# The second half of the q and k rotation on GpSimd: first stage of a two-layer kernel

## The chip, the cores and the metric

The kernel runs on one core of one Trainium2 chip, as one program in one launch. The metric is the time that the device takes for one execution, in microseconds. The engines are TensorE (PE), VectorE (DVE), ScalarE (ACT), GpSimd (POOL) and SyncE (SP), which issues most of the DMAs.

## The reference

Two layers of a small network run one after the other on 4096 tokens (2 sequences of 2048) of 256 features. Only the start of the first layer's attention is touched: the tokens are normalised, projected to q, k and v, and q and k are rotated by position:

```
def apply_rotary(x, emb):
    x1, x2 = (x[..., ::2], x[..., 1::2])
    sin, cos = (emb[..., ::2], emb[..., 1::2])
    return jnp.concatenate([x1 * cos - x2 * sin, x1 * sin + x2 * cos], axis=-1)
...
qkv = x @ qkv_w.T + qkv_b
q, k, v = jnp.split(qkv, 3, axis=-1)
...
scores = jnp.einsum('bhtd,bhsd->bhts', q, k) / math.sqrt(hd)
```

There are 16 heads of 16 features. The first half of each rotated head is x1 cos - x2 sin, the second half x1 sin + x2 cos. After the attention come an output projection, two groups of experts, a second layer with a gated recurrence, an MLP and a soft mixture of experts.

## The kernel before

The program is a sequence of stages; a barrier of all engines lies between the stages. The first is `phase_qkv`, the only one that the diff touches. It works on 32 tiles of 128 tokens, in N = 8 groups of GT = 4 tiles, the last index t below. Each engine has its own instruction stream in the order in which it is written, and the streams are tied by semaphores that count finished instructions.

For one group t the work goes round the engines like this. SyncE loads the tokens. VectorE computes mean and variance (`measure`, L301; `gather_stats`, L308; `add_eps`, L312). GpSimd turns them into scale and shift (`root`, L391 to L394). ScalarE applies them (`apply`, L451). TensorE transposes the tiles (`turn`, L416), ScalarE copies them out of PSUM (`keep`, L459), and TensorE multiplies with the weights (`project`, L426), one tile at a time into one of three PSUM buffers. VectorE adds the bias to each tile (`add_bias`, L320 for q and k into `qk_raw`, L322 for v), and then rotates the whole group of four tiles, q and k together, with six operations on 128x1024 elements: `cosines` (L329), `sines` (L332) and `subtract` (L336) give the first half, `second_sines` (L341), `second_cosines` (L344) and `add` (L348) the second half. The products read `qk_raw` with a step of two elements.

VectorE's order is written out by hand (L354 to L379): in round t stand the four biases of group t, with the statistics of group t + 2 and the rotation of group t - 1 between them. The semaphores `first_half` and `second_half` count three operations per group each. `qk_raw` has two buffers, so the first bias of a group must wait until the group two before it has been rotated:

```
def add_bias(t, i):
    v.wait_ge(projected, t * GT + i + 1)
    if t >= 2 and i == 0:
        v.wait_ge(first_half, 3 * (t - 1))
        v.wait_ge(second_half, 3 * (t - 1))
```

TensorE's order is: two projections of group t, the transposes of group t + 1, the other two projections. GpSimd has nothing in this stage but the eight roots. TensorE takes a PSUM buffer for a projection only when VectorE has added the bias of the tile three before.

Of the kernel before, what the change touches and what calls it, by code (L numbers as in the profile page):

```python
# [11 lines left out]
ALU = mybir.AluOpType  # L12
# [176 lines left out]
GT = 4  # L189
# [4 lines left out]
def flat(x):  # L194
    return x.rearrange("q a c -> q (a c)")
# [33 lines left out]
def phase_qkv(nc, sems, x, qkv_w, qkv_b, rope, qk_sb, v_sb, ident):  # L229
# [5 lines left out]
    N = NT // GT  # L235
    PAIRS = 3
    BN = 2 * GT + 1
    with Phase(nc, "qkv", sems) as ph:
# [15 lines left out]
        qk_raw = ph.sb("qk_raw", [P, 2, GT, H2, HE, 2])  # L254
        prod = ph.sb("prod", [P, 4, GT, H2, HE])
# [4 lines left out]
        consts_in = ph.sem("consts_in")  # L260
# [10 lines left out]
        biased = ph.sem("biased")  # L271
        first_half = ph.sem("first_half")
        second_half = ph.sem("second_half")
        block = ph.block()

        @block.sync
        def _(sp):
            def load(t):
                if t >= 2:
                    sp.wait_ge(applied, GT * (t - 1))  # L280
                sp.dma_start(x_in[:, t % 2, :, :], x[t * GP:(t + 1) * GP, :].rearrange("(n q) c -> q n c", q=P)).then_inc(x_landed[t % 2], 16)

            sp.dma_start(w_in[:, :, :], qkv_w.rearrange("(c p) d -> p c d", p=P)).then_inc(w_in_landed, 16)
            load(0)
            sp.dma_start(bias[:, :], row_broadcast(qkv_b)).then_inc(consts_in, 16)
            sp.dma_start(rope_sb[:, :, :, :], rope).then_inc(consts_in, 16)
            for t in range(1, N):
                load(t)

        def rotary(t, which):  # L290
            return rope_sb[:, which, t * GT:(t + 1) * GT, :].unsqueeze(2).to_broadcast([P, GT, H2, HE])

        def rotated(t, half):
            return qk_sb[:, t * GT:(t + 1) * GT, :].rearrange("q n (h e) -> q n h e", h=H2)[:, :, :, half * HE:(half + 1) * HE]

        @block.vector
        def _(v):
            def measure(t):
                v.wait_ge(x_landed[t % 2], 16 * (t // 2 + 1))
                for i in range(GT):  # L300
                    v.bn_stats(stats[:, t % 2, i, :], x_in[:, t % 2, i, :]).then_inc(norm, 1)  # L301

            def gather_stats(t):
                v.wait_ge(norm, BN * t + GT)
                if t >= 2:
                    v.wait_ge(roots, 3 * (t - 1))
                for i in range(GT):
                    v.bn_aggr(mv[:, t % 2, i, :], stats[:, t % 2, i, :]).then_inc(norm, 1)  # L308

            def add_eps(t):  # L310
                v.wait_ge(norm, BN * t + 2 * GT)
                v.tensor_scalar(veps[:, t % 2, :], mv[:, t % 2, :, 1], EPS, None, ALU.add).then_inc(norm, 1)  # L312
# [6 lines that stand above are left out]
                ps = ps_q[(t * GT + i) % PAIRS]  # L319
                v.tensor_tensor(qk_raw[:, t % 2, i, :, :, :].rearrange("q h d e -> q (h d e)"),  # L320
                                ps[:, 0:2 * D], bias[:, 0:2 * D], ALU.add).then_inc(biased, 1)
                v.tensor_tensor(flat(v_sb[:, t * GT + i:t * GT + i + 1, :]), ps[:, 2 * D:C3],  # L322
                                bias[:, 2 * D:C3], ALU.add).then_inc(biased, 1)

            def cosines(t):
                v.wait_ge(biased, 2 * GT * (t + 1))
                if t:
                    v.wait_ge(first_half, 3 * t)
                v.tensor_tensor(prod[:, 0, :, :, :], qk_raw[:, t % 2, :, :, :, 0], rotary(t, 0), ALU.mult).then_inc(first_half, 1)  # L329

            def sines(t):
                v.tensor_tensor(prod[:, 1, :, :, :], qk_raw[:, t % 2, :, :, :, 1], rotary(t, 1), ALU.mult).then_inc(first_half, 1)  # L332

            def subtract(t):
                v.wait_ge(first_half, 3 * t + 2)
                v.tensor_tensor(rotated(t, 0), prod[:, 0, :, :, :], prod[:, 1, :, :, :], ALU.subtract).then_inc(first_half, 1)  # L336

            def second_sines(t):
                if t:
                    v.wait_ge(second_half, 3 * t)  # L340
                v.tensor_tensor(prod[:, 2, :, :, :], qk_raw[:, t % 2, :, :, :, 0], rotary(t, 1), ALU.mult).then_inc(second_half, 1)  # L341

            def second_cosines(t):
                v.tensor_tensor(prod[:, 3, :, :, :], qk_raw[:, t % 2, :, :, :, 1], rotary(t, 0), ALU.mult).then_inc(second_half, 1)  # L344

            def add(t):
                v.wait_ge(second_half, 3 * t + 2)
                v.tensor_tensor(rotated(t, 1), prod[:, 2, :, :, :], prod[:, 3, :, :, :], ALU.add).then_inc(second_half, 1)  # L348
            for t in range(2):
                measure(t)  # L350
                gather_stats(t)
                add_eps(t)
            v.wait_ge(consts_in, 32)
            for t in range(N + 1):  # L354
                if t < N:
                    add_bias(t, 0)
                if t:
                    cosines(t - 1)
                if t + 2 < N:
                    measure(t + 2)  # L360
                if t:
                    sines(t - 1)
                if t < N:
                    add_bias(t, 1)
                if t + 2 < N:
                    gather_stats(t + 2)
                if t:
                    subtract(t - 1)
                    second_sines(t - 1)
                if t < N:  # L370
                    add_bias(t, 2)
                if t + 2 < N:
                    add_eps(t + 2)
                if t:
                    second_cosines(t - 1)
                if t < N:
                    add_bias(t, 3)
                if t:
                    add(t - 1)  # L379

        @block.gpsimd
        def _(pool):
            pool.memset(neg_half[:, :], -0.5).then_inc(set_up, 1)
            pool.memset(neg_one[:, :], -1.0).then_inc(set_up, 1)
            pool.wait_ge(set_up, 2)

            def root(t):
                pool.wait_ge(norm, BN * (t + 1))
                if t >= 2:
                    pool.wait_ge(applied, GT * (t - 1))  # L390
                pool.tensor_tensor(minus[:, t % 2, :], mv[:, t % 2, :, 0], neg_one[:, :], ALU.mult).then_inc(roots, 1)  # L391
                pool.tensor_tensor(rstd[:, t % 2, :], veps[:, t % 2, :], neg_half[:, :], ALU.pow).then_inc(roots, 1)
                pool.wait_ge(roots, 3 * t + 2)
                pool.tensor_tensor(shift[:, t % 2, :], minus[:, t % 2, :], rstd[:, t % 2, :], ALU.mult).then_inc(roots, 1)  # L394

            for t in range(N):
                root(t)

        @block.tensor
        def _(pe):  # L400
# [3127 lines left out]
```

## Time and profile before

| | |
|---|---|
| median of 3 runs | 4198.09 us (4192.57 to 4204.01) |
| the profiled execution | 4192.89 us |
| its span, first to last instruction | 4191.1 us |
| TensorE busy | 3493.6 us, 83% of the span |
| VectorE busy | 2477.3 us, 59% |
| ScalarE busy | 2102.1 us, 50% |
| GpSimd busy | 1171.8 us, 28% |

The rows further down are from this one execution. Times in them are in us from the first instruction, mean durations in ns. A line number (L329) is one of the kernel before. The first stage lies in the first 124.4 us of the span, and the attention follows.

### The profile page before, as it was taken

The page shows a single profiled execution, that of the slowest core. Times are in us where ns is not written, and L with a number is a line of the kernel's source. Part 1 is how long each engine was busy: PE and PEld are TensorE (multiplying, and loading weights), DVE is VectorE, ACT ScalarE, POOL GpSimd, SP SyncE. Part 2 cuts the span into 40 slices and gives each one's busy share as a digit, 9 for nine tenths or more (in the row PEclk, how much of TensorE's full clock was granted, in tenths as well). Part 3 has the DMA queues.
Part 4 walks back from the last instruction along what each step waited for, and adds up shares of the span by engine and source line. Part 5 has one row for each costly group of instructions (what it writes and reads, how often), then busy time and mean ns, then how long its engine had stood idle before and what let it go on. Part 6 is the DMA issues. An engine that isn't in the chain of part 4 may idle for free. (4 is left out here: it accounts for less than half of the span.)

```text
span 4191.1 us, 115443 instructions
## 1 busy us (share of the span) xinstructions
PE 3493.6 (83%) x41173; PEld 1838.9 (44%) x41175; DVE 2477.3 (59%) x5229; ACT 2102.1 (50%) x4024; POOL 1171.8 (28%) x2400
## 2 busy tenths in 40 slices
PE   8699999999999999760888967632779699898999
PEld 5223222222232232250565643522767566544678
DVE  7788888888888888673121257465245433235433
ACT  2488888888888888630343433311600122354332
POOL 1222222222222222026337852701633233110000
PEclk9799999999999999985999988555955699999999
DMA  1000000000000000733475533344722200233353
GB/s 54 6 7 6 6 6 6 7 6 7 6 6 7 6 6 6 262 110 117 159 238 171 164 108 129 119 153 146 257 65 74 80 11 0 101 130 129 116 184 124
DMA packets 274341, 345.03 MB, mean 82 GB/s; under 512 B 36768, under 2 KB 185248, under 8 KB 274208
## 3 DMA queue, kind: packets, MB, share of 16 engines
q1 hardware_dynamic: 237840, 288.88, 21.3%
q0 software_dynamic: 15888, 46.16, 3.5%
q10 hardware_dynamic: 20480, 8.40, 0.7%
q8 instruction: 61, 1.00, 0.1%
q14 instruction: 72, 0.59, 0.0%
HBM read 198.11 MB, written 135.79 MB: 80 GB/s over the span
## 5 line engine op out<-in xcount | busy, mean ns | idle before, releaser
L945 DVE TENSOR_REDUCE att_maxes<-att_ps_m 128x1 f32<-128x512 f32 x2048 | 1308.5, 686 | 231.4 <-PE att_ps_m L789 224.1
L900 ACT ACTIVATE att_prob<-att_ps_s 128x512 f32<-128x512 f32 x2048 | 1105.5, 599 | 223.2 <-PE att_ps_s L799 210.6
L799 PE MATMUL att_ps_s<-att_q_t,att_k_t 99*128 99x512 bf16 x2048 | 687.6, 386 | 8.7 <-ACT att_prob L900 7.9
L810 PE MATMUL att_ps_o<-att_prob,att_v_h 128*32 128x512 f32 x4096 | 546.3, 605 | 0.7 <-ACT att_prob L900 0.7
L787 PE MATMUL att_ps_m<-att_k_t,att_q_t 48*128 48x512 bf16 x1024 | 399.0, 390 | 16.2 <-DVE att_maxes L945 11.5
L789 PE MATMUL att_ps_m<-z_sb 48*128 48x512 bf16 x1024 | 399.5, 390 | 0.0
L787 PEld LDWEIGHTS att_ps_m<-att_k_t,att_q_t 48*128 48x128 bf16 x1024 | 94.6, 92 | 610.3 <-DVE att_maxes L945 510.0
L698 POOL CAST att_max_parts<-att_neg_max 128x4 bf16<-128x4 f32 x128 | 24.7, 193 | 1155.5 <-DVE att_neg_max L952 1155.5
L1573 DVE TENSOR_TENSOR experts_h<-experts_gs,experts_ps_g 128x128 f32<-128x128 f32 x192 | 55.3, 288 | 422.9 <-ACT experts_gs L1554 422.9
L799 PEld LDWEIGHTS att_ps_s<-att_q_t,att_k_t 99*128 99x128 bf16 x2048 | 157.7, 96 | 281.3 <-ACT att_prob L900 134.3
L1526 PE MATMUL experts_ps_g<-w_gu,experts_x_t 128*128 x768 | 219.8, 409 | 36.1 <-issue 18.1
L2676 ACT COPY mlp_o_t<-mlp_ps_ot 128x512 f32<-128x512 f32 x16 | 9.4, 586 | 345.4 <-PE mlp_ps_ot L2626 345.4
L1517 PE MATMUL experts_ps_t<-ident,experts_xs 128*128 128x128 f32 x384 | 75.4, 280 | 120.0 <-DMA experts_xs<-slots_x 120.0
L1526 PEld LDWEIGHTS experts_ps_g<-w_gu,experts_x_t 128*128 128x128 f32 x768 | 132.8, 193 | 87.0 <-issue 76.0
L1352 POOL DMA_INDIRECT slots_x<-z_sb,pos x128 | 128.8, 1006 | 125.5 <-DVE experts_h_t L1577 54.3
L1550 ACT COPY experts_x_t<-experts_ps_t 128x256 f32<-128x256 f32 x192 | 72.3, 377 | 137.8 <-PE experts_ps_t L1517 136.9
L2307 ACT ACTIVATE mix_wide<-mix_tp_in,halves 128x256 f32<-128x256 f32 x128 | 54.8, 498 | 164.3 <-DMA mix_fac_in<-factors 153.4
L1554 ACT ACTIVATE experts_gs<-experts_ps_g 128x128 f32<-128x128 f32 x192 | 53.3, 278 | 163.5 <-PE experts_ps_g L1526 163.5
L810 PEld LDWEIGHTS att_ps_o<-att_prob,att_v_h 128*32 128x32 f32 x4096 | 80.7, 108 | 117.4 <-issue 115.7
L1809 PE MATMUL comb_ps_p<-comb_w_s,comb_h_t 128*128 128x512 f32 (+1 forms) x256 | 103.7, 570 | 27.8 <-ACT comb_h_t L1834 27.8
L3098 PE MATMUL disp_ps_s<-disp_probs,z_sb 128*128 128x512 f32 x256 | 116.9, 600 | 4.8 <-ACT disp_probs L3145 4.8
L2474 PE MATMUL chain_ps_w<-chain_state,chain_w 32*32 32x32 f32 x4096 | 94.0, 244 | 30.4 <-POOL chain_fade L2454 12.5
(359 smaller groups left out, 6375.2 us busy)
## 6 DMA issues: line engine op xcount, KB each, us to landing
xf_t<-logits_t SPq DMA_DIRECT2D x16, 2048.0 KB, 8.5
slots_x<-zeros SPq DMA_DIRECT2D x97, 256.0 KB, 3.2
experts_xs<-slots_x SPq DMA_DIRECT2D x48, 512.0 KB
slots_y<-experts_y SPq DMA_DIRECT2D x48, 512.0 KB
logits_t<-sstat_logit SPq DMA_DIRECT2D x64, 256.0 KB
proj<-comb_pr SPq DMA_DIRECT2D x8, 1600.0 KB
mix_pr<-proj SPq DMA_DIRECT2D x32, 400.0 KB
gram_qk_in<-proj SPq DMA_DIRECT2D x32, 256.0 KB
```

The costliest lines, as they stand in the source:

```text
L787: pe.matmul(ps_m[bank(p, i)][:, :], q_t[0:LEADING, p, tile * P:(tile + 1) * P], k_t[0:LEADING, p, c * W:(c + 1) * W], start=True, stop=Tru ...
L789: pe.matmul(ps_m[bank(p, i + 1)][:, :], q_low[:, p, tile * P:(tile + 1) * P], k_low[:, p, (c + 1) * W:(c + 2) * W], start=True, stop=True) ...
L799: pe.matmul(ps_s[bank(p, i)][:, :], k_t[0:ROWS, p, tile * P:(tile + 1) * P], q_t[0:ROWS, p, chunk * W:(chunk + 1) * W], start=True, stop=T ...
L810: mm = pe.matmul(ps_o[i * VW:(i + 1) * VW, :], v_h[:, p, group * GK + i, :], prob[:, (j * GK + i) % (RING * GK), :], start=(group == 0), s ...
L900: nc.scalar.activation(prob[:, i % (RING * GK), :], ps_s[bank(p, i)][:, :], ACT.Exp, scale=SCALE).then_inc(expd.sem, 1)
L945: v.tensor_reduce(maxes[:, p, tile, c:c + 1], ps_m[bank(p, i)][:, :], X, ALU.max).then_inc(reduced.sem, 1)
L1352: pool.indirect_dma_start(out=slots_x, out_offset=bass.IndirectOffsetOnAxis(ap=pos[:, t, g, r:r + 1], axis=0), in_=xn_sb[:, t, :], in_offs ...
L1517: mm = pe.transpose(ps_t[p % 2][:, k * P:(k + 1) * P], xs[:, p, k * P:(k + 1) * P], ident[:, :])
L1526: mm = pe.matmul(ps_g[p % 2][:, 0:2 * HID], x_t[:, p % 2, k, :], w_gu[:, k, bass.ds(e, 1), :, :].rearrange("q a i h -> q (a i h)"), start= ...
L1809: mm = pe.matmul(ps_p[(t + i) % 3][:, a:b], h_t[:, k, i * P:(i + 1) * P], w_s[:, k, a:b], start=(k == 0), stop=(k == KD - 1))
L2474: mm = pe.matmul(ps_w[32 * s:32 * s + 32, j, 0:32], w[own, p, s, c, :], state[own, c % 2, s, :, :].rearrange("q e d -> q (e d)"), start=Tr ...
L3098: mm = pe.matmul(ps_s[:, k, n * GP:(n + 1) * GP], xf_sb[:, t, k * P:(k + 1) * P], probs[:, t % 2, n * GP:(n + 1) * GP], start=t % ST == 0, ...
```

## The change

The three operations of the second half, unchanged in form, move from VectorE's stream into GpSimd's. In VectorE's rounds they are left out, and the rest keeps its order. On GpSimd `second_sines` gets a wait for all biases of its group. The first two roots stand ahead; then, round by round, come the second sines of group t - 1, the root of group t + 2, the second cosines and the add of group t - 1. A wait for the constants (bias and rotation tables) is added ahead of the rounds.

```diff
@@ -335,17 +335,6 @@
-            def second_sines(t):
-                if t:
-                    v.wait_ge(second_half, 3 * t)
-                v.tensor_tensor(prod[:, 2, :, :, :], qk_raw[:, t % 2, :, :, :, 0], rotary(t, 1), ALU.mult).then_inc(second_half, 1)
-
-            def second_cosines(t):
-                v.tensor_tensor(prod[:, 3, :, :, :], qk_raw[:, t % 2, :, :, :, 1], rotary(t, 0), ALU.mult).then_inc(second_half, 1)
-
-            def add(t):
-                v.wait_ge(second_half, 3 * t + 2)
-                v.tensor_tensor(rotated(t, 1), prod[:, 2, :, :, :], prod[:, 3, :, :, :], ALU.add).then_inc(second_half, 1)
@@ -366,17 +355,12 @@
                 if t:
                     subtract(t - 1)
-                    second_sines(t - 1)
                 if t < N:
                     add_bias(t, 2)
                 if t + 2 < N:
                     add_eps(t + 2)
-                if t:
-                    second_cosines(t - 1)
                 if t < N:
                     add_bias(t, 3)
-                if t:
-                    add(t - 1)
@@ -393,8 +377,30 @@
-            for t in range(N):
-                root(t)
+            def second_sines(t):
+                pool.wait_ge(biased, 2 * GT * (t + 1))
+                if t:
+                    pool.wait_ge(second_half, 3 * t)
+                pool.tensor_tensor(prod[:, 2, :, :, :], qk_raw[:, t % 2, :, :, :, 0], rotary(t, 1), ALU.mult).then_inc(second_half, 1)
+
+            def second_cosines(t):
+                pool.tensor_tensor(prod[:, 3, :, :, :], qk_raw[:, t % 2, :, :, :, 1], rotary(t, 0), ALU.mult).then_inc(second_half, 1)
+
+            def add(t):
+                pool.wait_ge(second_half, 3 * t + 2)
+                pool.tensor_tensor(rotated(t, 1), prod[:, 2, :, :, :], prod[:, 3, :, :, :], ALU.add).then_inc(second_half, 1)
+
+            root(0)
+            root(1)
+            pool.wait_ge(consts_in, 32)
+            for t in range(N + 1):
+                if t:
+                    second_sines(t - 1)
+                if t + 2 < N:
+                    root(t + 2)
+                if t:
+                    second_cosines(t - 1)
+                    add(t - 1)
```

## Rows read from the trace of the kernel before

**Rows 1.** Busy time of each engine in one stretch; length first, counts in brackets.
```profile
48.00:60.00 12.00, 11.41 (x40) 6.83 (x40) 11.87 (x24) 2.76 (x6) 3.09 (x3) 1.00 0.13 44
```

**Rows 2.** Time line of VectorE, groups 1 and 2: start, duration, operation.
```profile
42.68 0.16 DVE L312 TENSOR_SCALAR qkv_veps<-qkv_mv 128x4 f32<-128x4 f32 x1
42.75 1.22 DVE L344 TENSOR_TENSOR qkv_prod<-qkv_qk_raw,qkv_rope 128x1024 f32<-128x1024 f32 x1
...
46.17 0.69 DVE L320 TENSOR_TENSOR qkv_qk_raw<-qkv_ps_q,qkv_bias 128x512 f32<-128x512 f32 x1
...
47.10 1.22 DVE L329 TENSOR_TENSOR qkv_prod<-qkv_qk_raw,qkv_rope 128x1024 f32<-128x1024 f32 x1
48.24 1.40 DVE L301 BATCH_NORM_STATS2 qkv_stats<-qkv_x_in 128x6 f32<-128x256 f32 x4
...
53.00 1.22 DVE L341 TENSOR_TENSOR qkv_prod<-qkv_qk_raw,qkv_rope 128x1024 f32<-128x1024 f32 x1
54.14 0.69 DVE L320 TENSOR_TENSOR qkv_qk_raw<-qkv_ps_q,qkv_bias 128x512 f32<-128x512 f32 x1
...
55.07 0.16 DVE L312 TENSOR_SCALAR qkv_veps<-qkv_mv 128x4 f32<-128x4 f32 x1
```

**Rows 3.** Time lines of TensorE and of ScalarE; brackets: idle before, releaser.
```profile
25.84 10.48 PE L426 MATMUL qkv_ps_q<-qkv_w_t,qkv_xn_t 128*128 128x512 f32 x32
...
37.03 10.49 PE L426 MATMUL qkv_ps_q<-qkv_w_t,qkv_xn_t 128*128 128x512 f32 x32
48.25 1.09 PE L416 MATMUL qkv_ps_t<-ident,qkv_xn 128*128 128x128 f32 x8 [0.74 <-ACT qkv_xn L451]
...
58.52 2.08 ACT L451 ACTIVATE qkv_xn<-qkv_x_in,qkv_shift,qkv_rstd 128x256 f32<-128x256 f32 x4 [8.44 <-POOL qkv_shift L394]
```

**Rows 4.** Time line of GpSimd: two roots.
```profile
29.80 0.20 POOL L391 TENSOR_TENSOR qkv_minus<-qkv_mv,qkv_neg_one 128x4 f32<-128x4 f32 x1 [14.55 <-DVE qkv_veps L312]
...
31.03 0.20 POOL L394 TENSOR_TENSOR qkv_shift<-qkv_minus,qkv_rstd 128x4 f32<-128x4 f32 x1
42.92 1.10 POOL L391 TENSOR_TENSOR qkv_minus<-qkv_mv,qkv_neg_one 128x4 f32<-128x4 f32 x1 [11.69 <-DVE qkv_veps L312]
```

**Rows 5.** GpSimd's instructions by line and form: busy us, mean ns, idle before.
```profile
L2755 POOL TENSOR_TENSOR mlp_base<-mlp_base,mlp_rows 128x1024 f32<-128x1024 f32 x8 | 18.8, 2345 | 0.6
...
L1972 POOL TENSOR_TENSOR gains<-gains,gram_beta 128x2048 f32<-128x2048 f32 x4 | 15.3, 3828 | 0.0
...
L1964 POOL TENSOR_TENSOR decay<-decay,gram_g 128x120 f32<-128x120 f32 x4 | 2.6, 654 | 0.3
```

**Rows 6.** Time line of VectorE: groups 6 and 7, and the last add.
```profile
95.72 0.69 DVE L320 TENSOR_TENSOR qkv_qk_raw<-qkv_ps_q,qkv_bias 128x512 f32<-128x512 f32 x1
...
106.68 0.69 DVE L320 TENSOR_TENSOR qkv_qk_raw<-qkv_ps_q,qkv_bias 128x512 f32<-128x512 f32 x1 [0.34 <-PE qkv_ps_q L426]
...
123.14 1.23 DVE L348 TENSOR_TENSOR qk_sb<-qkv_prod 128x1024 f32<-128x1024 f32 x1
```

**Rows 7.** Time line of VectorE and GpSimd in a later stage.
```profile
3331.65 1.23 DVE L2718 TENSOR_TENSOR mlp_y<-mlp_y,mlp_rows 128x1024 f32<-128x1024 f32 x1
...
3381.74 1.21 DVE L2716 TENSOR_TENSOR mlp_y<-mlp_ps_y,z_sb 128x1024 f32<-128x1024 f32 x1
3381.90 2.36 POOL L2760 TENSOR_TENSOR mlp_xn<-mlp_xn,mlp_rows 128x1024 f32<-128x1024 f32 x1 [1.49 <-DVE mlp_xn L214]
3382.98 2.35 DVE L2718 TENSOR_TENSOR mlp_y<-mlp_y,mlp_rows 128x1024 f32<-128x1024 f32 x1
3384.54 3.01 POOL L2763 TENSOR_TENSOR z_sb<-mlp_xn,mlp_rows 128x1024 f32 x1 [0.29 <-POOL mlp_xn L2760]
3385.37 1.41 DVE L202 BATCH_NORM_STATS2 mlp_stats<-mlp_y 128x6 f32<-128x256 f32 x4
```

**Rows 8.** TensorE early in the stage: time line, and by form in 16.8:23 (mean ns).
```profile
14.29 1.94 PE L416 MATMUL qkv_ps_t<-ident,qkv_xn 128*128 128x128 f32 x8 [3.93 <-ACT qkv_xn L451]
...
L426 PE MATMUL qkv_ps_q<-qkv_w_t,qkv_xn_t 128*128 128x512 f32 x6 | 5.0, 965 | 0.7 <-ACT qkv_xn_t L459 0.7
```

## The prediction

> **What bounds the kernel now.** I read the page's busy shares first, but they are means over many stages, so I went to the busy time of each engine in stretches of the first stage. In a stretch of 12 us in its middle VectorE is busy 11.87 us and TensorE 11.41 us [rows 1]: the two are close, and it takes the order of the work to say which one sets the pace. The time line of VectorE over one group of four tiles shows it without a pause: the bias of tile 0 of group 2 starts at 46.17, the same of group 6 at 95.72 [rows 2, 6], which is 12.39 us a group. TensorE's time line shows it working through the groups early in the stage at 11.19 us each (25.84 to 37.03), and from 48.25 on it waits 0.74 us for ScalarE's normalised tiles at each turn [rows 3]. These come from GpSimd's root, and that from VectorE's variance (L312). So VectorE's 12.39 us set the pace, and TensorE could do 11.19. After the last bias, VectorE ends the stage with the last group's rotation, at 123.14 + 1.23 = 124.37 [rows 6].
>
> **What the diff closes.** It takes three of VectorE's operations per group (L341, L344, L348) and gives them to GpSimd, in this order: second sines of group t-1, root of t+2, second cosines of t-1, add of t-1. Two ties matter. The root waits for the variance of t+2, which VectorE issues after its third bias of group t. And the first bias of group t+1 waits (L318) until GpSimd's add of t-1 has read the buffer that it overwrites. With both, GpSimd stands idle until the variance, and VectorE then stands idle until the add: what was a load of one engine becomes a loop through two. Its length is what I have to work out; A is the start of the first bias of a group.
>
> **Step 1, from A to the variance.** Now 55.07 - 46.17 = 8.90 us, in which the second sines take 54.14 - 53.00 = 1.14 [rows 2]. Without them 7.76.
>
> **Step 2, the root.** It starts 0.24 after the variance (42.68 to 42.92) [rows 2, 4]. Its first operation takes 1.10 there, as L344 of VectorE is just running (42.75 to 43.97), but 0.20 in group 2, where VectorE has nothing of that sort, and the three together then 1.43 (29.80 to 31.23) [rows 4]. After the edit only a bias (from PSUM) follows the variance, so 1.43: the root ends 9.43 after A. What ScalarE and TensorE then do has room: normalising takes 2.08 [rows 3], so the turn can begin about 11.6 after A, while VectorE reads the tile behind it, the third bias of the next group, only 8 us into that group.
>
> **Step 3, price of a big GpSimd operation.** None of this form (128x1024 f32, two inputs, one of them with every second element) is in the trace. The same size with plain inputs takes 2.35 us (2345 ns) as an add and 2.36 as a product [rows 5, 7]; 128x2048 with one input repeated along the row takes 3.83; and 128x120 with steps of 64 bytes takes 0.654 [rows 5]. With 0.20 for a tiny one [rows 4] the last two give, scaled to 1024 elements, (3.83 - 0.20)/2 + 0.20 = 2.0 and (0.654 - 0.20)/116 x 1020 + 0.20 = 4.2 us: these are the bounds. I take 2.35 for all three, because the product's step of 8 bytes is much nearer to 4 than to 64, and the add's inputs are plain.
>
> The Trainium skill (GPSIMD Engine Reference, section 7, pitfalls) says that reads cost about half more once the step exceeds 8 bytes. Our step is 8 bytes exactly, so by that rule the products stay at the plain price and the sum below is unchanged; were the edge one step lower, half more on the two products would be about 3.5 us each and the sum some 17 us higher, an estimate from that page. No row here has a step of 8 bytes over a long row, so this stays a reason for the order of my chances only.
>
> **Step 4, cosines and add.** The cosines start as the root ends. The add waits for both products; such a gap is 0.28 (3384.26 to 3384.54) [rows 7] where VectorE gets in between, and I take 0.2 without that, and 0.03 more until VectorE follows GpSimd (both my estimates). So A of the next group is 7.76 + 0.24 + 1.43 + 2.35 + 0.2 + 2.35 + 0.03 = 14.36 us later, if nothing else gets in the way. Already that is longer than 12.39.
>
> **Step 5, the two engines hold each other.** In a later stage (the time line of 3381 to 3386) an addition of VectorE with two SBUF inputs starts at 3382.98 while GpSimd's product runs (3381.90 to 3384.26), and takes 2.35 instead of 1.23; it ends at 3385.33, 1.07 after GpSimd's end. GpSimd's next operation then takes 3.01 instead of 2.35. VectorE's operation with a PSUM input (1.21) and its statistics (1.41 for four) are not held [rows 7]. The 1.10 above is the same thing in this very stage. So an operation of VectorE with two SBUF inputs and one of GpSimd don't run together. In the new loop GpSimd begins the second sines of the next group right after its add, some 0.13 after A, and is done at A + 2.48. VectorE comes to its cosines at A + 0.93 (47.10 against 46.17 before) and has to wait; it is through at A + 3.55, and goes on at 3.59 instead of 48.24 - 46.17 = 2.07 [rows 2]. The loop is 1.5 us longer: 15.85.
>
> **Step 6, the whole stage.** The group 1 loop is not held, since its second sines are done before VectorE's cosines: variance at 42.68 - 1.13 = 41.55, plus 6.6 (steps 2 and 4) gives group 2 its first bias at 48.15, against 46.17. Four loops of 15.85 bring group 6 to 111.55, against 95.72. There the root is gone, and the three operations of either engine follow each other in turns: 0.13 + 3 x (2.35 + 1.07) = 10.4 to the end of VectorE's subtraction, then two biases of 0.93, so 12.3 us to group 7 (now 106.68 - 95.72 = 10.96), and 12.3 more for group 7, whose matmuls are ready by then. The last rotation has nothing beside it: 10.4. The stage ends at 111.55 + 12.3 + 12.3 + 10.4 = 146.5 instead of 124.4: **22 us later**. The attention behind it begins with a barrier and takes the delay as it is.
>
> Work that I cost at nothing: the added waits on constants (the biases need them far earlier) and on all biases (ended before GpSimd comes to it); TensorE's pauses, as its 11.19 us fit into 15.85. Queued behind GpSimd's second sines is the root, but it cannot start before A + 7.8, and they end at A + 2.5.
>
> **Against the times.** The profiled execution took 4192.9 us, span 4191.1; the median of the three runs is 4198.1. The sum gives 4215 against the former and 4220 against the latter; I put down 4217. About 0.3% (12.6 us) is what a measurement of this kernel can tell from no change.
>
> **Rivals.**
> 1. *The two engines don't hold each other here* (the place: cosines against second sines, and the last three groups). Then the loop is 14.36; group 6 starts at 48.15 + 4 x 14.36 = 105.6, group 7 at 113.0 (GpSimd's three take 7.4), TensorE ends the last matmul some 15 after group 6's start and the biases at 121.3; GpSimd's last three take 7.3, end 128.6: +4.2 us, 4197 to 4202, no change that can be told. It decides from about half of the holding on: below 12.6 us. Against it speak both rows of holding; for it, that the two long ones are of plain operands only. 0.15.
> 2. *The products cost the price of long steps*, 4.2 us each: 1.85 more on the sines and on the cosines, so 1.85 + 4 x 3.7 + 3 x 3.7 = 28 us on top, 4243 to 4248. 0.09.
> 3. *TensorE becomes the bound*, because its clock falls in the new pauses (about 3 us between the fourth projection of a group and the first of the next). At the start of the stage, after a pause of 3.93 us, its eight transposes took 1.94 us instead of 1.09, and the first matmuls of 128x512 965 ns each [rows 3, 8]. One projection at that rate changes nothing, as there is room; if all ran so, a group would take 11.19 x 1.94 / 1.09 = 19.9 us, four loops 16 more and the last two groups some 13 more than in my sum: 4244 to 4249. Against it: TensorE is busy for two thirds of the new loop. 0.04.
> 4. *TensorE's 11.19 us become the pace*, faster: each big operation would have to fit (11.19 - 7.76 - 0.24 - 1.43 - 0.23)/2 = 0.77 us, against a lowest bound of 2.0. Even then only some 5 x 1.2 us plus half of the last rotation are to be had, about 10 us, 4183 to 4188, under 0.3%. 0.02.
> My forecast has the rest, 0.70. Its own range is that of a big operation between 2.0 and 2.6: it stands 23 times in the sum (2 + 4 x 3 + 3 x 3), so 8 us less and 6 us more: 4207 to 4226.
>
> **Range and chances.** 4201 to 4245 takes in the bounds of the price and the upper edge of rival 1, and leaves out most of rivals 1, 3 and 4. Slower by over 0.3%: forecast nearly whole, 2 and 3, less its lower edge: 0.78. Within 0.3%: rival 1 and that edge: 0.20. Faster: 0.02.
>
> **What would show it.** In the profile after: 128x1024 operations on GpSimd of about 2.35 us and the second sines and cosines not far above the add; the first bias of VectorE waiting some 5.5 us for GpSimd's add; cosines of VectorE about 2.6 instead of 1.22; groups 15.8 us apart; first attention work 22 us later, and the rest of the span unchanged. It is wrong if the bias waits for TensorE instead, if VectorE's cosines keep 1.22, or if the products are far from 2.35.

## The result and the profile after

The changed kernel takes 4221.03 us (median of 9 runs, 4210.88 to 4230.53) against 4197.69 us of the kernel before (10 runs, 4192.57 to 4204.01): the ratio is 1.0054, with a 95% interval of 1.0043 to 1.0065. It is slower by some 23 us, where the sum had given 22. The profiled execution took 4228.12 us, with a span of 4226.4. In the changed kernel GpSimd's second sines, second cosines and add are L384, L387 and L391, and its root is L375 to L378. VectorE's lines are those of before; the projections are L432. In the runs further down these numbers differ by a few lines.

The time line of VectorE over one round of the changed kernel (start, duration, operation, and in brackets the idle time before and its releaser) answers to [rows 2]:

```profile
62.67 0.69 DVE L320 TENSOR_TENSOR qkv_qk_raw<-qkv_ps_q,qkv_bias 128x512 f32<-128x512 f32 x1 [5.54 <-POOL qk_sb L391]
...
63.62 2.56 DVE L329 TENSOR_TENSOR qkv_prod<-qkv_qk_raw,qkv_rope 128x1024 f32<-128x1024 f32 x1
66.09 1.39 DVE L301 BATCH_NORM_STATS2 qkv_stats<-qkv_x_in 128x6 f32<-128x256 f32 x4
67.41 1.20 DVE L332 TENSOR_TENSOR qkv_prod<-qkv_qk_raw,qkv_rope 128x1024 f32<-128x1024 f32 x1
...
71.79 0.15 DVE L312 TENSOR_SCALAR qkv_veps<-qkv_mv 128x4 f32<-128x4 f32 x1
71.86 0.68 DVE L320 TENSOR_TENSOR qkv_qk_raw<-qkv_ps_q,qkv_bias 128x512 f32<-128x512 f32 x1
72.46 0.41 DVE L322 TENSOR_TENSOR v_sb<-qkv_ps_q,qkv_bias 128x256 f32<-128x256 f32 x1
78.40 0.69 DVE L320 TENSOR_TENSOR qkv_qk_raw<-qkv_ps_q,qkv_bias 128x512 f32<-128x512 f32 x1 [5.53 <-POOL qk_sb L391]
```

And GpSimd over the same round, which answers to [rows 4]:

```profile
62.69 2.40 POOL L384 TENSOR_TENSOR qkv_prod<-qkv_qk_raw,qkv_rope 128x1024 f32<-128x1024 f32 x1
72.03 0.20 POOL L375 TENSOR_TENSOR qkv_minus<-qkv_mv,qkv_neg_one 128x4 f32<-128x4 f32 x1 [6.93 <-DVE qkv_veps L312]
72.18 1.02 POOL L376 TENSOR_TENSOR qkv_rstd<-qkv_veps,qkv_neg_half 128x4 f32<-128x4 f32 x1
73.27 0.20 POOL L378 TENSOR_TENSOR qkv_shift<-qkv_minus,qkv_rstd 128x4 f32<-128x4 f32 x1
73.42 2.40 POOL L387 TENSOR_TENSOR qkv_prod<-qkv_qk_raw,qkv_rope 128x1024 f32<-128x1024 f32 x1
75.91 2.36 POOL L391 TENSOR_TENSOR qk_sb<-qkv_prod 128x1024 f32<-128x1024 f32 x1
78.41 2.40 POOL L384 TENSOR_TENSOR qkv_prod<-qkv_qk_raw,qkv_rope 128x1024 f32<-128x1024 f32 x1
```

Read together they are the loop. VectorE's first bias at 62.67 starts a round; its variance (L312) comes at 71.79; GpSimd, idle for 6.93 us until then, does the root, the second cosines and the add, which ends at 78.27; VectorE, idle for 5.53 us, starts the next round at 78.40. That is 15.73 us, against 12.39 in the kernel before. The cosines (L329) take 2.56 instead of the 1.22 of [rows 2] and end at 66.18, 1.09 us after GpSimd's second sines.

From group 6 on the root is gone, and the two engines take turns. On VectorE (this answers to [rows 6]), then on GpSimd:

```profile
109.84 0.69 DVE L320 TENSOR_TENSOR qkv_qk_raw<-qkv_ps_q,qkv_bias 128x512 f32<-128x512 f32 x1 [5.54 <-POOL qk_sb L391]
...
110.78 2.56 DVE L329 TENSOR_TENSOR qkv_prod<-qkv_qk_raw,qkv_rope 128x1024 f32<-128x1024 f32 x1
113.26 3.41 DVE L332 TENSOR_TENSOR qkv_prod<-qkv_qk_raw,qkv_rope 128x1024 f32<-128x1024 f32 x1
...
121.77 0.68 DVE L320 TENSOR_TENSOR qkv_qk_raw<-qkv_ps_q,qkv_bias 128x512 f32<-128x512 f32 x1
...
138.54 3.30 DVE L336 TENSOR_TENSOR qk_sb<-qkv_prod 128x1024 f32<-128x1024 f32 x1
```

```profile
112.22 3.38 POOL L387 TENSOR_TENSOR qkv_prod<-qkv_qk_raw,qkv_rope 128x1024 f32<-128x1024 f32 x1
115.67 3.22 POOL L391 TENSOR_TENSOR qk_sb<-qkv_prod 128x1024 f32<-128x1024 f32 x1
...
140.84 3.20 POOL L391 TENSOR_TENSOR qk_sb<-qkv_prod 128x1024 f32<-128x1024 f32 x1
```

Each of the long ones lasts its own time plus what the other engine's operation still needs: 3.41 = 2.3 + 1.1 on VectorE (L332), 3.38 = 2.3 + 1.1 on GpSimd (L387). The stage ends at 140.84 + 3.20 = 144.04, against 124.37. The first operation of the attention on GpSimd starts at 147.46, against 127.43 before: 20.0 us later.

TensorE answers to [rows 3] with a pause of about 3 us in each round, 3.02 in this one, put down to VectorE's bias, whose PSUM buffer it needs. First its time line, then its granted clock over the round in the busy times (length; busy us and count for PE, PEld, DVE, ACT, POOL; granted clock; DMA share; GB/s):

```profile
69.69 5.40 PE L432 MATMUL qkv_ps_q<-qkv_w_t,qkv_xn_t 128*128 128x512 f32 x16 [3.02 <-DVE v_sb L322]
75.64 1.09 PE L422 MATMUL qkv_ps_t<-ident,qkv_xn 128*128 128x128 f32 x8 [0.55 <-ACT qkv_xn L457]
```

```profile
62.67:78.40 15.73, 11.90 (x42) 6.67 (x41) 10.19 (x20) 3.15 (x6) 8.49 (x6) 1.00 0.09 32
```

The clock stays at its upper level (1.00, which is 2.4 GHz), and the projections after the pause run at their usual pace: 5.40 us for two tiles, where four take 10.49 in [rows 3]. The lower level (0.50) shows only behind TensorE's last matmul of the stage.

What lies behind the first stage takes 15 us more in this profile than in that of before: the last stages are 35 us late, not 20. Most of this is a matter of the two single executions: the one of before took 4.8 us less than its kernel's median, the one of the changed kernel 7.1 us more than its own. The last two runs below take this up.

### The profile page after: what moved, and what is told of

Its sections match the earlier page's. It is cut to its first block and busy times, and to the rows that moved or that the text cites. A ratio compares the mean times of both kernels' runs of the same rounds, so it can differ in the third digit from the quotient of the medians.

```text
span 4226.4 us, 115450 instructions
## 1 busy us (share of the span) xinstructions
PE 3506.1 (83%) x41173; PEld 1847.2 (44%) x41175; DVE 2474.8 (59%) x5205; ACT 2101.2 (50%) x4024; POOL 1224.8 (29%) x2424
## 5 line engine op out<-in xcount | busy, mean ns | idle before, releaser
L3362 PE MATMUL scomb_ps_o<-z_sb,scomb_probs 128*128 128x256 f32 x512 | 114.9, 388 | 4.9 <-ACT scomb_probs L3385 4.9
```

What stands on the lines that cost most here:

```text
L3362: mm = pe.matmul(ps_o[i % 2][:, 0:D], probs[:, p, j, i * P:(i + 1) * P], slots_out[:, b, j, :], start=(j == 0), stop=(j == JT - 1))
```

## The experiments

The theory has two parts: a **loop** (first bias, variance, root, second cosines, add, first bias) that sets 15.73 us a group, and the **holding** of VectorE's operations with two SBUF inputs and GpSimd's by each other. The rivals: that GpSimd's slower operations and the holding make the delay wherever the root stands; that the cosines are slow for a reason of their own; that GpSimd's part costs something in any order. The first four runs were timed together against the kernel before (4197.06 us, 29 runs).

**The root behind the add.** GpSimd's order alone is changed.

```diff
                 if t:
                     second_sines(t - 1)
+                    second_cosines(t - 1)
+                    add(t - 1)
                 if t + 2 < N:
                     root(t + 2)
-                if t:
-                    second_cosines(t - 1)
-                    add(t - 1)
```

> GpSimd does second sines, second cosines and add of group t-1 first and the root of t+2 behind them; all else as in the changed kernel. Theory (the pace of 15.73 us a group is a loop: variance, root, cosines, add, first bias): the loop is cut, since the add no longer waits for the variance; what is left is VectorE's round with its three operations held by GpSimd's, about 13.0 us a group, first-stage end near 130 us instead of 144.0, whole time about 8 us above the kernel before (4206). Rival (GpSimd's three long operations and the holding alone make the delay, wherever the root stands): 15.7 us a group and 20 us above, as in the changed kernel.

Measured: 4210.33 us, ratio 1.0029 (1.0020 to 1.0038). VectorE waits no more for the add in the rounds of the loop. GpSimd's time line in this run:

```profile
57.83 2.40 POOL L384 TENSOR_TENSOR qkv_prod<-qkv_qk_raw,qkv_rope 128x1024 f32<-128x1024 f32 x1
60.20 3.39 POOL L387 TENSOR_TENSOR qkv_prod<-qkv_qk_raw,qkv_rope 128x1024 f32<-128x1024 f32 x1
63.66 3.22 POOL L391 TENSOR_TENSOR qk_sb<-qkv_prod 128x1024 f32<-128x1024 f32 x1
69.06 0.20 POOL L375 TENSOR_TENSOR qkv_minus<-qkv_mv,qkv_neg_one 128x4 f32<-128x4 f32 x1 [2.17 <-DVE qkv_veps L312]
...
70.46 2.40 POOL L384 TENSOR_TENSOR qkv_prod<-qkv_qk_raw,qkv_rope 128x1024 f32<-128x1024 f32 x1
```

A group takes 70.46 - 57.83 = 12.63 us (13.0 was expected), and the stage ends at 126.71 + 3.20 = 129.9. The loop theory stands, and the rival that the order does not matter (15.7) falls. What is left of the 12.63 us is the holding. VectorE, which now waits for nothing, is held in all three of its operations, so that they last 3.19, 2.11 and 2.16 us instead of 1.2 each:

```profile
58.12 3.19 DVE L329 TENSOR_TENSOR qkv_prod<-qkv_qk_raw,qkv_rope 128x1024 f32<-128x1024 f32 x1
...
62.55 2.11 DVE L332 TENSOR_TENSOR qkv_prod<-qkv_qk_raw,qkv_rope 128x1024 f32<-128x1024 f32 x1
...
65.81 2.16 DVE L336 TENSOR_TENSOR qk_sb<-qkv_prod 128x1024 f32<-128x1024 f32 x1
```

GpSimd is held too (second cosines 3.39, add 3.22), but it has 2.17 us to spare in the round. The whole time is 4 us more than expected, while the stage is as expected; that part lies behind the stage.

**A third buffer.** The other end of the loop is cut: `qk_raw` gets three buffers. For want of space the products lie in `z_sb`, which this stage does not use otherwise.

```diff
-        qk_raw = ph.sb("qk_raw", [P, 2, GT, H2, HE, 2])
+        qk_raw = ph.sb("qk_raw", [P, 3, GT, H2, HE, 2])
...
-                if t >= 2 and i == 0:
-                    v.wait_ge(first_half, 3 * (t - 1))
-                    v.wait_ge(second_half, 3 * (t - 1))
+                if t >= 3 and i == 0:
+                    v.wait_ge(first_half, 3 * (t - 2))
+                    v.wait_ge(second_half, 3 * (t - 2))
```

> The raw q and k get a third buffer (the products move to the space of a tensor that is used only later), so the first bias of a group waits for the add of three groups before, not two; GpSimd's order stays that of the changed kernel. Theory: the same loop is cut at its other end, the wait of VectorE's first bias for GpSimd's add is gone; about 13.0 us a group, first stage near 130 us, whole time about 8 us above the kernel before. Rival (the root's place behind the long operations holds up ScalarE and TensorE): no gain, TensorE waits, 15.7 us a group.

Measured: 4202.50 us, ratio 1.0014 (1.0005 to 1.0022), again 12.63 us a group (GpSimd's second cosines start 12.64 apart, at 56.81, 69.44 and 82.08), and the stage ends at 129.5. With GpSimd's order untouched, the wait of the bias was worth 14.6 us of the stage. Two cuts at two places give the same pace, so it was one loop. The rival of this run, that the root's place holds up TensorE, falls: between 45 and 100 us TensorE waits for ScalarE's tiles for 3.0 us in four waits together.

**Statistics ahead of the cosines.** Only VectorE's order changes, so that its cosines come when the second sines are about through.

```diff
-                if t:
-                    cosines(t - 1)
                 if t + 2 < N:
                     measure(t + 2)
+                if t:
+                    cosines(t - 1)
```

> Only VectorE's order changes: the statistics of group t+2 (1.31 us) stand ahead of the cosines, so the cosines come when GpSimd's second sines are about done. Theory (VectorE's operation with two SBUF inputs is held while GpSimd's runs): the cosines last about 1.3 instead of 2.56 us, the loop is 1.2 us shorter, 14.5 us a group, stage end 5 us earlier than 144.0, whole time about 16 us above the kernel before. Rival (the cosines are slow for another reason, such as their own operands): 2.5 us for the cosines and 15.7 us a group as they were.

Measured: 4218.47 us, ratio 1.0049 (1.0035 to 1.0062). The interval cannot tell this from the changed kernel, but VectorE's time line can:

```profile
61.89 0.69 DVE L320 TENSOR_TENSOR qkv_qk_raw<-qkv_ps_q,qkv_bias 128x512 f32<-128x512 f32 x1 [5.53 <-POOL qk_sb L391]
62.83 1.40 DVE L301 BATCH_NORM_STATS2 qkv_stats<-qkv_x_in 128x6 f32<-128x256 f32 x4
64.14 1.25 DVE L329 TENSOR_TENSOR qkv_prod<-qkv_qk_raw,qkv_rope 128x1024 f32<-128x1024 f32 x1
...
76.31 0.69 DVE L320 TENSOR_TENSOR qkv_qk_raw<-qkv_ps_q,qkv_bias 128x512 f32<-128x512 f32 x1 [5.53 <-POOL qk_sb L391]
```

The same cosines on the same data take 1.25 instead of 2.56 us, a group 76.31 - 61.89 = 14.42 (14.5 expected), and the stage ends at 136.12 + 3.20 = 139.3, 4.7 us earlier. So the long cosines were the holding, and nothing of their own. The loop is still there, with its wait of 5.53 us.

**In turn.** VectorE does its three operations in one block after a group's last bias, GpSimd the second half of the same group behind that block; the last group stays on VectorE whole.

```diff
+            for t in range(N):
+                add_bias(t, 0)
...
+                add_bias(t, 3)
+                cosines(t)
+                sines(t)
+                subtract(t)
+            last_second_half(N - 1)
...
+            for t in range(N - 1):
                 if t + 2 < N:
                     root(t + 2)
+                pool.wait_ge(first_half, 3 * (t + 1))
+                second_sines(t)
+                second_cosines(t)
+                add(t)
```

> VectorE does the first half of a group in one block right after its last bias; GpSimd does the root of t+2 and then, once that block is through, the second half of the same group; the last group's second half is done by VectorE. No two long SBUF operations of the two engines then run beside each other, and no bias waits for an add. Theory: no loop and no holding, TensorE sets the pace, about 11.3 us a group against 12.39 in the kernel before, stage end near 116 us instead of 124.4, whole time about 7 us below the kernel before (ratio 0.998). Rival (GpSimd's part costs VectorE or TensorE something in any order): 12.4 us a group or more, time not below the kernel before.

Measured: 4193.45 us, ratio 0.9984 (0.9974 to 0.9994): below the kernel before by 0.16%. That is too little for one run to show, but the interval of these runs lies clear of 1. TensorE's time line has no pause in it, VectorE's cosines their own 1.22 us, and VectorE now waits for TensorE's tiles:

```profile
46.67 1.04 PE L421 MATMUL qkv_ps_t<-ident,qkv_xn 128*128 128x128 f32 x8
47.55 10.49 PE L431 MATMUL qkv_ps_q<-qkv_w_t,qkv_xn_t 128*128 128x512 f32 x32
57.87 1.04 PE L421 MATMUL qkv_ps_t<-ident,qkv_xn 128*128 128x128 f32 x8
```

```profile
52.91 0.69 DVE L320 TENSOR_TENSOR qkv_qk_raw<-qkv_ps_q,qkv_bias 128x512 f32<-128x512 f32 x1 [1.48 <-PE qkv_ps_q L431]
...
53.97 1.22 DVE L329 TENSOR_TENSOR qkv_prod<-qkv_qk_raw,qkv_rope 128x1024 f32<-128x1024 f32 x1
```

A group takes 57.87 - 46.67 = 11.20 us, the pace of TensorE alone in [rows 3], and the stage ends at 115.44 + 1.23 = 116.7, 7.7 us before that of the kernel before. Of these 7.7 us the whole time shows 3.6, with an interval of 2.5 to 10.9 that holds both. Moving the same three operations, for seven of the eight groups, pays when neither engine meets the other's; what costs is the meeting and the loop, not GpSimd's slowness.

**Long steps.** In the kernel in turn, the two products of groups 0 to 6 read a filled tensor with longer steps in place of raw q and k, so that their second half is not computed.

```diff
+            pool.memset(spare[:, :, :], 0.5).then_inc(set_up, 1)
...
+            every_fourth = spare[:, 0:4 * GT, :].rearrange("q n c -> q (n c)").rearrange("q (g h e d) -> q g h e d", g=GT, h=H2, d=4)[:, :, :, :, 0]
+            every_eighth = spare[:, 0:8 * GT, :].rearrange("q n c -> q (n c)").rearrange("q (g h e d) -> q g h e d", g=GT, h=H2, d=8)[:, :, :, :, 0]
...
-                pool.tensor_tensor(prod[:, 2, :, :, :], qk_raw[:, t % 2, :, :, :, 0], rotary(t, 1), ALU.mult).then_inc(second_half, 1)
+                pool.tensor_tensor(prod[:, 2, :, :, :], every_fourth, rotary(t, 1), ALU.mult).then_inc(second_half, 1)
...
-                pool.tensor_tensor(prod[:, 3, :, :, :], qk_raw[:, t % 2, :, :, :, 1], rotary(t, 0), ALU.mult).then_inc(second_half, 1)
+                pool.tensor_tensor(prod[:, 3, :, :, :], every_eighth, rotary(t, 0), ALU.mult).then_inc(second_half, 1)
```

`spare` is `z_sb`; `every_fourth` has a step of 4 elements (16 bytes), `every_eighth` one of 8 (32 bytes).

> As the kernel of the run in turn, but GpSimd's two products of groups 0 to 6 read, in place of raw q and k, a tensor filled with a constant, with a step of 16 bytes (second sines) and of 32 bytes (second cosines); the second half of q and k of these groups is thus not computed. It measures the price that the prediction had bounded by 4.2 us. The rule that reads cost half more beyond a step of 8 bytes: both products well above 2.41, near 3 to 3.6 us, alike for 16 and 32 bytes. Rival (the step of one input is free and the 0.654 us of the short operation with 64 bytes in all operands comes from something else, as its output): 2.4 us for both. The stage should stay paced by TensorE at 11.2 us a group in either case, as GpSimd has room for some 2.4 us more.

GpSimd's operations by line and form in this run (busy us, mean ns):

```profile
L387 POOL TENSOR_TENSOR qkv_prod<-z_sb,qkv_rope 128x1024 f32<-128x1024 f32 x7 | 20.1, 2873 | 18.8 <-DVE qk_sb L336 18.7
L390 POOL TENSOR_TENSOR qkv_prod<-z_sb,qkv_rope 128x1024 f32<-128x1024 f32 x7 | 19.8, 2836 | 0.0
```

2.87 us at 16 bytes and 2.84 at 32, against 2.41 at 8: a step above 8 bytes costs a fifth more, alike for both. The products also read another tensor there, with constant values; whether that alone costs anything was not tried. Both expectations missed: neither half more nor nothing. The expectation for the pace missed too. Half a microsecond more on each product takes the root into VectorE's next block, where it is held:

```profile
43.45 1.18 POOL L378 TENSOR_TENSOR qkv_minus<-qkv_mv,qkv_neg_one 128x4 f32<-128x4 f32 x1
44.58 2.00 POOL L379 TENSOR_TENSOR qkv_rstd<-qkv_veps,qkv_neg_half 128x4 f32<-128x4 f32 x1
46.66 0.36 POOL L381 TENSOR_TENSOR qkv_shift<-qkv_minus,qkv_rstd 128x4 f32<-128x4 f32 x1
```

```profile
49.19 1.09 PE L424 MATMUL qkv_ps_t<-ident,qkv_xn 128*128 128x128 f32 x8 [2.23 <-ACT qkv_xn L459]
```

The root takes 3.6 us instead of 1.4 (43.45 to 47.02), and TensorE waits 2.23 us in every other group. The one execution took 4201.95 us. The room that I had put at 2.4 us in the kernel in turn is about 0.3 us: there the root starts at 42.45 and VectorE's next block at 42.77.

**The two kernels once more**, one execution each.

> The kernel before once more, to see how far the stages behind the first one differ from one execution to the next. If the 15 us by which the profile of the changed kernel lies further behind than its first stage explains is chance of single executions, this profile will also differ by up to 10 us from the first one in the stages that move the most data, with the first stage at 124.4 within 1 us; if it is bound to the kernel, this profile repeats the first one within 2 us throughout.

> The changed kernel once more. First stage ends at 144.0 within 1 us. If what is left over behind it is chance, the start of the second layer's stages lies anywhere from 15 to 35 us behind those of the kernel before; if it is an effect of the change, again some 34 us behind.

The kernel before took 4203.0 us, with the attention at the same 127.4 and the last stages 10.2 us later than in its first profile. Of the delay 7.5 us came in the stages of the experts and the rest in the second layer. The changed kernel took 4220.68 us: its first stage ends at 145.49, half a microsecond outside what was expected, its attention starts 21.5 us behind the first profile of before, its last stages 28 us. So two executions of one program differed by up to 10 us behind the first stage, and by 1.4 us within it. The 15 us of the first profile are no effect of the move that these runs show; 20.0 and 21.5 us are what the first stage gives, and the ratio's interval of 1.0043 to 1.0065 (18 to 27 us) holds both. For the run with the root behind, 8 to 16 us were measured and the stage explains 6: those 2 us or more stay open. In the runs with the statistics ahead and in turn the medians, too, lie 6 and 4 us above what the stage gives, within their intervals, and with a third buffer they don't; so a few microseconds behind the stage that come with the move are not excluded.

## Why the prediction was right, step by step, and where it missed

- *The variance comes 7.76 us into the round, or 9.28 with the holding of step 5.* It is 71.79 - 62.67 = 9.12.
- *The root starts 0.24 later and takes 1.43.* 0.24, and 73.42 - 72.03 = 1.39. The 1.10 of the first operation [rows 4] is back to 0.20; VectorE's long operation beside it is gone.
- *The price, 2.35 for all three.* 2.40, 2.40 and 2.36. The Trainium skill's rule (GPSIMD Engine Reference, section 7) that reads pay beyond a step of 8 bytes agrees with 2.40 at 8 bytes; at 16 and 32 bytes the runs show a fifth more and not half, and there the measurement decides. The upper bound of 4.2 us, scaled from the 0.654 of [rows 5], was far too high for one input with long steps; what makes that short operation slow was not tried.
- *The gaps, 0.2 and 0.03.* 0.09 ahead of the add and 0.13 ahead of VectorE: the single estimates were off, and it is luck that their sum came out, 0.22 against 0.23.
- *The holding.* Expected 2.6 us for the cosines, measured 2.56. The Trainium skill (GPSIMD Engine Reference, section 8, Key points) says that GpSimd contends with VectorE's instructions with two SBUF inputs. The traces agree, and they show how: one engine's operation waits until the other's is through, in either direction (2.56 and 3.41 us for 1.2 on VectorE, 3.38 for 2.4 on GpSimd).
- *The loop of 15.85.* It is 15.73: the second sines start 0.02 after the bias, not 0.13. Four of them were expected to take 63.4 us, and took 109.84 - 47.37 = 62.47.
- *12.3 and 12.3 us for groups 6 and 7, 10.4 for the last rotation.* 11.93, then 133.95 - 121.77 = 12.2, then 10.1.
- *22 us in all.* The mis-sized term is this sum, 22.2 against 19.7 at the end of the stage in the profile: 0.9 from the loops, 0.8 from what follows them, and the remaining 0.8 from the first bias, which in this execution came 1.05 us earlier (21.45 against 22.50), less 0.3 on the way to group 2. The change is not the cause: in the second execution of the changed kernel the first bias came at 22.53, and the stage ended 21.1 us late. So that the median is 23 us off, next to the sum's 22, is in part luck: the first stage gave about 20 to 21, and the rest lies behind it.
- *The turn can begin 11.6 us into the round* (step 2) was wrong by the holding, which I added only three steps later: 75.64 - 62.67 = 12.97. It cost nothing, as TensorE had that room.

Of the rivals, the first (no holding) is excluded by the cosines, the second (products at the price of long steps) by their 2.40 us, the third (a falling clock) by the granted 1.00 over the rounds. A pause of about 3 us was foreseen, and is 3.02. The fourth, TensorE's pace, came about only in the run in turn, at 11.20 us a group.

The price of the third rival rested on rows that do not bear it out. The slow transposes of [rows 8] follow a pause, but the granted clock of the kernel before is 1.00 there, and TensorE was slow ahead of the pause already: the transposes of the weights took 3.42 us for 12, which is 0.29 each, against 1.09 for 8, or 0.14, later. What slows TensorE at the start of the stage stays open. First the transposes of the weights, then the busy times of the stretch with the slow ones, with columns as above:

```profile
6.94 3.42 PE L406 MATMUL qkv_ps_t<-ident,qkv_w_in 128*128 128x128 f32 x12 [6.94 <-DMA qkv_w_in<-in_L_attn_qkv_w]
```

```profile
14.00:17.00 3.00, 2.04 (x9) 1.67 (x9) 0.00 (x0) 1.47 (x4) 1.17 (x3) 1.00 0.49 147
```

## What to carry to other kernels

Before moving work from a busy engine to an idle one, follow the waits once round: if the moved work waits for something that the first engine makes late, and the first engine waits for the moved work early in its next round, the times add and the idle engine is no help. Ask then whether the two engines can run beside each other at all: GpSimd's operations and VectorE's with two SBUF inputs here did not, so put them where they don't meet, behind a wait if need be. Nearly the same work on GpSimd was worth +20 us or -8 us of the stage by the order on the two engines; in the latter case the last group stayed on VectorE.

## What the runs showed of the hardware

- A GpSimd operation of 128x1024 with two inputs costs 2.35 us with plain operands, 2.40 to 2.41 with one input at a step of 8 bytes, and 2.84 to 2.87 at 16 or 32 bytes.
- Where GpSimd and VectorE both had long SBUF operations in a row, they alternated one by one (2.3 and 1.1 us in turn), and in these traces neither engine got two through while the other had one waiting.
- VectorE's statistics (1.39 to 1.41 us for four) and its biases from PSUM (0.69) kept their times beside GpSimd's long operations.
- Even an operation of 128x4 with a single SBUF input was held: VectorE's 0.16 us for the variance's constant rose to between 0.88 and 1.29 in the five rounds of the run with long steps, here beside GpSimd's add (52.75 to 55.10). So the holding is not confined to operations with two SBUF inputs:

```profile
53.84 1.29 DVE L312 TENSOR_SCALAR qkv_veps<-qkv_mv 128x4 f32<-128x4 f32 x1
```
